# Finishing a unit's attention outputs one step later in the next unit (second and fourth attention)

## The edit

Eight conditions on the step number are raised by one, in the queues of ScalarE, TensorE and VectorE alike. In the iteration that follows a unit, its outputs are turned at step 1 (was 0), divided at step 3 (was 2), turned back and copied at step 4 (was 3), projected at step 5 (was 4), and their statistics are taken at step 6 (was 5). The first group of values of the current unit is weighted at step 4 (was 3), behind the turning back as before. The normalisation's end at step 9, the loads, the splits and the other groups of values stay where they are. Three conditions marked `behind` or `last`, for work of the last feed-forward part beside the last units of the fourth attention, move with them.

```diff
@@ ScalarE
                             if k == 2 and A:
                                 maxima_copy(i, 1, par)
-                            if k == 3 and D:
+                            if k == 4 and D:
                                 outputs_copy(i - 1)
-                            if behind and k == 3:
+                            if behind and k == 4:
                                 gate_exp(1)
@@ TensorE
-                            if k == 0 and D:
+                            if k == 1 and D:
                                 outputs_transpose(i - 1)
...
                                 maxima_transpose(i, 1, par)
-                            if k == 3 and D:
+                            if k == 4 and D:
                                 outputs_back(i - 1)
-                            if k == 3 and A:
+                            if k == 4 and A:
                                 values(i, 0, par)
-                            if k == 4 and D:
+                            if k == 5 and D:
                                 project_out(i - 1)
@@ VectorE
-                            if k == 2 and D_:
+                            if k == 3 and D_:
                                 normalise(i - 1)
-                            if behind and k == 2:
+                            if behind and k == 3:
                                 ties("rank16", E16)
...
-                            if k == 5 and D_:
+                            if k == 6 and D_:
                                 result_stats(i - 1)
-                            if last and k == 5:
+                            if last and k == 6:
                                 logits(0)
```

## The computation

```python
def _L1_attn_ref(x, Wqkv, bqkv, Wout, bout):          # 16 heads of 8
    qkv = (x @ Wqkv.T + bqkv).reshape(B, S, H, 3 * dk).transpose(2, 0, 1, 3)
    q, k, v = jnp.split(qkv, 3, axis=-1)
    attn = jax.nn.softmax(jnp.einsum('hbqd,hbkd->hbqk', q, k) * scale, axis=-1)
    o = jnp.einsum('hbqk,hbkd->hbqd', attn, v).transpose(1, 2, 0, 3).reshape(B, S, D)
    return o @ Wout.T + bout

def _L3_attn_ref(x, Wc_down, Wq_up, Wkv_up, Wc_proj): # 16 query heads, one key and value head
    latent = x @ Wc_down
    q = (latent @ Wq_up).reshape(Bsz, Tlen, N_HEAD, HEAD_DIM)
    k, v = split(latent @ Wkv_up)
    att = softmax(where(causal, einsum('bthd,bsd->bhts', q, k) * scale, -inf))
    return einsum('bhts,bsd->bthd', att, v).reshape(Bsz, Tlen, C) @ Wc_proj

x = x + _layernorm(attn(_layernorm(x)))               # around each part
```

## Where the time went without the edit

| what | value |
|---|---|
| time, median of 3 runs | 1426.34 us (1423.11 to 1429.43) |
| the profiled execution | 1429.44 us, span 1427.6 us |
| TensorE (PE) busy | 1166.2 us, 82% of the span |
| VectorE (DVE) busy | 1044.9 us, 73% |
| ScalarE (ACT) busy | 727.0 us, 51% |
| GpSimd (POOL) busy | 423.7 us, 30% |
| maxima L2182 | 155.1 us, 256 instructions of 620 ns |
| exponentials L737 | 136.8 us, 256 instructions of 543 ns |

### Profiler output for the unedited kernel

How to read it: one execution, slowest core, us unless ns; L and a number is a source line. 1 busy time by engine, 2 the same in 40 slices (tenths; PEclk the granted TensorE clock), 3 DMA queues, 4 the chain that set the end, 5 groups by cost and what they waited for, 6 DMA issues and landing times.

```text
span 1427.6 us, 27186 instructions
## 1 busy us (share of the span) xinstructions
PE 1166.2 (82%) x9362; PEld 835.4 (59%) x9362; DVE 1044.9 (73%) x2899; ACT 727.0 (51%) x1186; POOL 423.7 (30%) x639
## 2 busy tenths in 40 slices
PE   5989898999987777758677878687779888888887
PEld 3666667888863333337444444576667445557776
DVE  7888875666666777736778998778886676768886
ACT  4445433333334666646476777443434566654442
POOL 5545441000033342212545554213122233201110
PEclk9999998999995999978798999798899899999999
DMA  8000000000000000000000000000000000000001
GB/s 344 1 1 1 1 1 0 0 0 0 0 1 1 1 1 0 1 1 1 1 1 1 0 1 2 1 1 1 1 1 2 1 3 0 2 2 1 1 1 30
DMA packets 5846, 14.64 MB, mean 10 GB/s; under 512 B 240, under 2 KB 4464, under 8 KB 5360
## 3 DMA queue, kind: packets, MB, share of 16 engines
q1 hardware_dynamic: 5744, 13.33, 2.5%
HBM read 12.28 MB, written 1.05 MB: 9 GB/s over the span
## 4 chain that ended last, share of the span: by engine, by line
issue 33%; PE 30%; DVE 18%; DVEq 6%; POOLq 5%; ACT 5%; POOL 4%; ACTq 0%
PE PS L1899 5%; PE PS L1908 3%; PE PS L1290 2%; PE PS L1203 2%; PE PS L1118 2%; POOL trs L416 2%; PE PS L1095 2%; PE PS L1487 1%; DVE w_l0f L2421 1%; PE PS L1224 1%; PE PS L1117 1%; PE PS L1230 1%; DVE sbuf L2089 1%; DVE h L1961 1%; DVE mx L2182 1%
## 5 line engine op out<-in xcount | busy, mean ns | idle before, releaser
L2182 DVE TENSOR_REDUCE mx<-PS 128x2 f32<-128x512 f32 (+1 forms) x256 | 155.1, 620 | 73.7 <-PE PS L1234 32.9
L737 ACT ACTIVATE w_l0f<-PS 128x512 f32<-128x512 f32 (+1 forms) x256 | 136.8, 543 | 96.1 <-PE PS L1241 46.7
L414 POOL TENSOR_TENSOR tve<-tmv,eps 128x2 f32<-128x2 f32 x64 | 14.7, 229 | 496.4 <-DVE tmv L1970 297.2
L1899 PE MATMUL PS<-hT_padded,w_l0f 128*128 128x256 f32 x512 | 122.2, 385 | 0.0
L1899 PEld LDWEIGHTS PS<-hT_padded,w_l0f 128*128 128x128 f32 x512 | 94.7, 194 | 11.0
L1027 ACT ACTIVATE sg<-PS 128x512 f32<-128x512 f32 x64 | 38.2, 597 | 120.3 <-PE PS L1899 120.3
L1658 PE MATMUL PS<-w_l2f,y 128*128 128x128 f32 x512 | 75.8, 295 | 18.7 <-ACT y L900 9.5
L1658 PEld LDWEIGHTS PS<-w_l2f,y 128*128 128x128 f32 x512 | 71.3, 208 | 26.7 <-ACT y L900 16.3
L2421 DVE SCALAR_TENSOR_TENSOR w_l0f<-w_l0f 128x768 f32<-128x768 f32 x64 | 67.5, 1055 | 17.8 <-ACT w_l0f L812 16.5
L3083 DVE TENSOR_TENSOR y<-sg,PS 128x512 f32<-128x512 f32 x64 | 43.9, 687 | 49.9 <-ACT sg L1027 42.6
L1908 PE MATMUL PS<-w_l0f,y 128*128 128x128 f32 x512 | 69.0, 278 | 6.1 <-DVE y L3083 6.1
(11 more groups left out here) (499 smaller groups left out, 3309.5 us busy)
## 6 DMA issues: line engine op xcount, KB each, us to landing
w_l0f<-in_l0f SPq DMA_DIRECT2D x1, 3076.0 KB, 17.7
w_l2f<-in_l2f SPq DMA_DIRECT2D x1, 2214.0 KB, 18.8
w_l3f<-in_l3f SPq DMA_DIRECT2D x1, 1736.0 KB, 22.6
w_l0a<-in_l0a SPq DMA_DIRECT2D x1, 960.0 KB, 7.6
result<-X SPq DMA_DIRECT2D x1, 896.0 KB, 4.6
X<-in_x SPq DMA_DIRECT2D x1, 768.0 KB, 10.9
PT<-in_cbf SPq DMA_DIRECT2D x1, 640.0 KB, 8.7
w_l1f<-in_l1f SPq DMA_DIRECT2D x1, 582.0 KB, 14.8
```

The lines of the kernel that those rows point to most:

```text
L737: act.activation(P8[:, hh % 8, 0:width], PS[:, hh % 2, 0:width], ACT.Exp, scale=SM_SCALE).then_inc(a["pt"], 1)
L1899: ins = pe.matmul(PS[:, 2 * (c % 2) + g, b * L:(b + 1) * L], w("l0f", "w1")[:, at:at + P], hT[:], start=True, stop=True)
L2182: dve.tensor_reduce(mx[:, hh, 0:nm], PS[:, 2 + hh % 2, 0:nm * keys].rearrange("p (t k) -> p t k", t=nm), AX.X, ALU.max).then_inc(a["mx"], 1)
```

## Timing with the edit

Change in run time: +0.93%.

The changed kernel takes 1441.76 us (median of 10 runs, 1430.17 to 1455.34) against 1426.29 us (10 runs, 1420.34 to 1432.48). The ratio is 1.0093, with a 95% interval of 1.0069 to 1.0117. It is slower both times; the size is 6 to 13 us. In each measurement one run of the changed kernel (1455.34 and 1455.93 us) was slow, at a lower mean granted clock (0.905 and 0.903), and is left out of the ratio.

What follows compares the result with a forecast made beforehand. No engine was taken to be full; what counts is which wait ends last at each place. Added 6.5 us (5 x 0.5 + 5 x 0.8) less 1.6 us gave about +5 us: 1431 us, range 1421 to 1442.

Steps and rivals of the forecast that it cites:

- The gap stays when the transposes leave it: Start of a unit: the projection still waits for ScalarE's next copy, so step 0 gets no shorter without the 1.09 us transposes.
- In the fourth attention, 0.8 us more per unit from the turning: Behind step 1 the transposes meet a gap of only about 0.3 us: 0.8 us more in each of five units.
- In the second attention, 0.5 us more per unit from the turning: Behind step 1 TensorE idles 0.55 us for VectorE's load, hiding part of 1.09 us: 0.5 us more in five units.
- The division and the turning back keep their relation, one step on, for no cost: One step later, TensorE should again idle 0.49 us for the quotients, as VectorE divides only after step 3's maximum.
- The last two units of each attention gain 0.4 us each: Units 6 and 7 project nothing, so the 1.02 us copy wait is hidden: 0.4 us gained in each of four, -1.6 us.
- The way to the other side: VectorE absorbs added TensorE time; the 0.49 us quotient wait vanishes in 14 units: some 9 us less, 1417 us; faster 0.1.
- The sum: Whole kernel: 6.5 us more in projecting units, 1.6 us less in the last ones, about +5 us; within 0.5% given 0.58.

## Looking back

### Why the time rose

A unit is one of the eight sequences, and the start of a unit is counted from ScalarE's output copy, the first of two copies in a row. On TensorE the unit before is turned by eight transposes, and a first and a second projection follow for the unit two ahead, with matmuls of score blocks between them.

The main cause: in the fourth attention the eight transposes that turn a unit's outputs (1.09 us on TensorE) used to run while TensorE had to wait for ScalarE in any case. The change moved them to a place where nothing waits, and the gap they left stayed open. In the five units that also project queries two units ahead, TensorE's wait ahead of the first projection went from none to 7.1 us in sum, the 2.4 us ahead of the transposes went, 1.0 us was added ahead of turning back, and the units together grew from 106.4 to 111.9 us. A second profile of both kernels shows the same 5.5 us to 0.02 us; the spans of that second pair differ by 1433.0 - 1427.3 = 5.7 us, and what the other stages gain and lose, up to 1.8 us each, nearly cancels. In the first pair the spans differ by 12.1 us, of which these units are 5.5. With only the turning put back to step 0 the kernel took 1430.0 us (ratio to the kernel before 1.0013); with the turning alone moved, everything else as before, 1435.2 us (ratio 1.0044).

Point by point:

- **The gap stays when the transposes leave it.** Right. The first projection waits for ScalarE's second copy with or without them: in the fourth attention it starts 2.09 us after the start of the first copy before, and 1.98 us after. Step 0 gained 0.1 us for 1.09 us of work taken out. In the second attention it is 2.01 and 1.99 us. (The second copy takes 1.03 us and not 1.02, which changes nothing.)
- **In the fourth attention, 0.8 us more per unit from the turning.** Right in kind, a little small. With the turning alone moved, a unit at full clock lasts about 22.1 us instead of 21.1, and the second projection starts 0.98 us later. The forecast took off about 0.3 us for a gap ahead of the second projection. There is none: in the trace of the kernel before, matmuls of the score blocks fill the time up to its start. The transposes take 1.02 us there from their start to that of the second projection, and nearly all of it is added. With the transposes still in step 1 but behind the second projection, a unit lasted 21.9 us where the change as made has 22.4: in these units half of the cost is the held-up projection, half the TensorE time that now stands among busy steps. The whole kernel did not get faster by this move (1437.2 us, against 1434.5 for the changed kernel beside it), so this split rests on the units at full clock of one profile.
- **In the second attention, 0.5 us more per unit from the turning.** Mis-sized. With the turning alone moved, a unit lasts 0.1 us longer (23.8 us against 23.7, both at a granted clock of 0.93). The 0.55 us of waiting ahead of the second projection was that of one unit; over the five units it is 3.3 us, up to 0.98 us in one, and it is gone when the transposes stand there. The transposes also push the second projection by 0.93 us, start to start, and not by 1.09. It starts 0.2 to 0.3 us later in four units and no later in one.
- **The division and the turning back keep their relation, one step on, for no cost.** This step failed. TensorE's wait for the quotients was to stay at 0.49 us in the second attention, and is 1.47 us; in the fourth it went from 3.7 to 4.7 us over five units. One step later VectorE must first take a maximum whose scores have only just been made; at the old place TensorE had its transposes of the maxima and a step to run while VectorE divided. With everything but the turning moved, a unit of the second attention lasts about 0.3 us longer, one of the fourth 0.1 us, and the kernel took 1.9 us more (ratio 1.0013, interval 0.9998 to 1.0028).
- **The last two units of each attention gain 0.4 us each.** This failed too, in three of the four. Without a projection to wait for, TensorE does run ahead at step 0; but step 2 still began 2.57 us after the output copy in the second attention's unit 6, as before. In the changed kernel TensorE waits there 0.41 us for one of ScalarE's exponentials, which runs behind the two copies. Only the fourth attention's last unit got shorter at equal clock, by 0.5 us (14.55 to 14.06); its unit 6 got 0.4 us longer (19.14 to 19.58). In the second attention's last unit the gain of the turning was there but went to the later division: 12.9 us before, 13.4 with everything but the turning moved, 13.0 with the whole change, all at full clock.
- **The way to the other side: waits for VectorE's maxima absorb the added TensorE time, and the wait for the quotients vanishes.** Neither came. In the second attention TensorE's waits ahead of the score matmuls were 10.1 us over five units before and 10.2 us with the turning alone moved. They fell to 4.0 us when the division and what follows it moved, and so covered most of the longer waits that came with this (for the quotients 7.3 us instead of 2.5); there was no gain. In the fourth attention the wait for maxima was 0.5 us in all, so little could be absorbed.
- **The sum.** Forecast +5 us, 1431 us, most likely within half a per cent. The time lay inside the range both times measured, but the rise was +13 us (ratio 1.0093) in the first measurement and +6 us (1.0045) in the second. The parts, measured alone by their ratios, add to 6.3 + 1.9 = 8.2 us. That +6 lies so near to +5 is partly luck: the turning cost more in the fourth attention and less in the second than forecast, the later division cost what was put at nothing, and three of the four gains of 0.4 us were missing.

What the first measurement has beyond 8 us is not settled. It goes in part with TensorE's granted clock. Over nine of its runs the mean clock was 0.921, and the time ran from 1430.2 us at 0.932 to 1444.8 us at 0.910 and 1445.6 us at 0.918; in the second measurement's five runs the clock was 0.923 to 0.929 and the time 1431.3 to 1435.8 us. In the first profile the iterations that begin the fourth attention, in which no outputs are turned yet, took about 3 us longer at a clock of 0.76 than in the second profile of the same kernel at 0.84: TensorE ran at half clock for 27 us there, and for 17 us in every other profile taken for this comparison. Whether the change makes such stretches more frequent was not shown. Moving the first values alone, the only part of the change that acts in those iterations, made the kernel 0.2% faster.

The Trainium skill, in "Perfetto Trace Analysis", section Optimization Strategy, advises to find the gaps between an engine's slices and what blocks them, and to make that dependency start sooner or complete faster. Here the blocker of the gap is ScalarE's pair of copies (1.02 and 1.03 us, one behind the other). The change moved TensorE's work and left the copies where they were. The traces fit that advice: a gap of 1.4 us in the fourth attention and 1.67 us in the second stayed open ahead of the first projection.

### What to carry to other kernels

A wait that looks like the price of an instruction may be a gap that the next instruction in the queue has anyway. Before an instruction is moved out of it, look at what the one behind it waits for: if that ends just as late, the work was free where it stood, and it costs its full length where the queue is busy. And whether work costs anything at its new place is read from the wait that stands right behind that place, start to start and over all rounds of the loop: 3.3 us of waiting in five rounds swallowed most of eight transposes in one loop, and in the other loop there was no wait and they cost about 1 us a round.

### What the runs showed of the hardware

The granted clock of TensorE changes within one attention, and a unit's length with it. In the second profile of the changed kernel, three successive units of the second attention (windows; the clock stands third from the end):

```profile
467.30:492.90 25.60, 19.56 (x199) 10.00 (x200) 17.71 (x49) 16.08 (x26) 8.36 (x13) 0.87 0.01 2
492.90:515.60 22.70, 16.69 (x199) 8.76 (x200) 17.70 (x49) 16.08 (x26) 8.36 (x13) 1.00 0.01 1
515.60:539.90 24.30, 18.26 (x199) 9.60 (x200) 17.76 (x49) 16.10 (x26) 8.36 (x13) 0.93 0.00 0
```

The same instructions took 25.6, 22.7 and 24.3 us at 0.87, 1.00 and 0.93. This spread, 2.9 us for one unit, is larger than what the change itself does to a unit, so units are compared here at equal clock. The Trainium skill ("TensorE: Matmul & The Clock Gate", Part 1, What's actually happening) names two states of the array's clock, 1.2 and 2.4 GHz. The traces agree: the eight transposes, 1.09 us at a granted clock of 1.00, take 1.97 us at the start of unit 1 in the first profile of the changed kernel, and the window over them shows 0.50:

```profile
474.60:476.50 1.90, 1.90 (x11) 1.90 (x10) 0.85 (x3) 0.60 (x1) 0.36 (x1) 0.50 0.05 13
```
